# Self and cross attention in one stage: three score slots, one bank for side jobs, another order of side jobs and transfers

### Which function is being tuned?

```python
theta_q = Q * inv_w + phase_bias            # theta_k likewise
sim = cos(theta_q) @ cos(theta_k).T + sin(theta_q) @ sin(theta_k).T
x = x + (softmax(sim / sqrt(128)) @ V) @ Wo + bo
q, k, v = heads(norm(x) @ Wq + bq), heads(ctx @ Wk + bk), heads(ctx @ Wv + bv)
out = softmax(q @ k.T / 4) @ v              # 16 heads of 16
x = x + relu(out @ W1 + b1) @ W2 + b2
e = argmax(norm(x) @ Wr + br)               # one of 8 experts a token
x = x + gate * (gelu(norm(x) @ W1[e] + b1[e]) @ W2[e] + b2[e])
```

### What was edited?

Cross scores have three slots of two banks (0 to 5) in place of two. The lead still uses banks 4 and 5 for its side jobs; in the cross steps all side jobs share bank 7. There a value pair of chunks 2 and 3 is a product by itself, which VectorE adds to a sum in SBUF. In a step the side job stands between the value products and the second score pair, on TensorE as on ScalarE. Two score tiles, two value pairs and the output projection of chunk 1 move from the lead into the steps, and the jobs are dealt out anew over the steps. Keys are loaded by groups of heads in four batches, the first ahead of the first query chunk, the others behind it; the whole-precision copies of keys and queries are stored later. Cut to its core:

```diff
 
-JOBS = ("ss", "den", "wo", "turn", "q", "ct")
...
-    tail = lambda s: ([("den", s, 0)], [("wo", s, 0), ("wo", s, 1)], [("turn", s, 0), ("turn", s, 1)], [("q", s, 0), ("q", s, 1)])
-    lead, parts = [], dict(zip((0, 2, 4, 5), tail(0)))
+    tail = lambda s: [("den", s, 0), ("wo", s, 0), ("wo", s, 1), ("turn", s, 0), ("turn", s, 1), ("q", s, 0), ("q", s, 1)]
+    lead, parts = [], {0: tail(0)[:1], 2: tail(0)[1:3], 4: tail(0)[3:5], 5: tail(0)[5:]}
     for i in range(S_PAIRS):
         lead += scores(1, i) + [("sv", 1, i - 1) if i else ("sv", 0, S_PAIRS - 1)] + parts.get(i, [])
-    lead += scores(2, 0) + [("sv", 1, S_PAIRS - 1), ("den", 1, 0)] + scores(2, 1) + [("sv", 2, 0), ("wo", 1, 0), ("wo", 1, 1), ("sv", 2, 1)]
+    lead += scores(2, 0) + [("sv", 1, S_PAIRS - 1), ("den", 1, 0)]
     steps = [[] for _ in range(STEPS + 2)]
-    for k, part in zip((2, 4), tail(1)[2:]):
-        steps[k] += part
-    for s, at in ((2, (60, 68, 72, 74)), (3, (120, 123, 127, 129))):
-        for k, part in zip(at, tail(s)):
-            steps[k] += part
-    for j in range(2, 2 * S_PAIRS):
-        s, i = 2 + j // S_PAIRS, j % S_PAIRS
-        k = 2 + 15 * j // 2 if s == 3 else 6 + 9 * (j - 2)
-        for back, item in zip((0, 2, 5), scores(s, i) + [("sv", s, i)]):
-            steps[k + back].append(item)
+    for items, at in ((tail(1)[1:], (1, 2, 5, 6, 8, 9)), (tail(2), (61, 70, 71, 76, 77, 79, 80)), (tail(3), (121, 124, 125, 130, 131, 134, 135))):
+        for k, item in zip(at, items):
+            steps[k].append(item)
     for u in range(NQ * NG - 1):
-        steps[MT * (u + 1) + 4].append(("ct", u, 0))
-    number, n = {}, 0
-    for items in [lead] + steps:
-        for item in items:
-            if item[0] in JOBS:
-                number[item] = n
-                n += 1
-    number[("ct", NQ * NG - 1, 0)] = n
-    return lead, steps, number
+        steps[MT * (u + 1) + 3].append(("ct", u, 0))
+    for s, first, last in ((2, 3, 60), (3, 62, 120)):
+        items = [item for i in range(S_PAIRS) for item in scores(s, i) + [("sv", s, i)] if item not in lead]
+        free = [k for k in range(first, last) if not steps[k]]
+        for n, item in enumerate(items):
+            steps[free[n * len(free) // len(items)]].append(item)
+    spot, counts = {}, [0, 0, 0]
+    for item in lead + [item for items in steps for item in items] + [("ct", NQ * NG - 1, 0)]:
+        if item[0] != "sv" or item[1] >= LEAD_UNITS:
+            b = sum(counts) % 2 if item in lead else 2
+            spot[item] = b, counts[b]
+            counts[b] += 1
+    return lead, steps, spot
 
 
...
 
         down_bank = (7, 4)
-        SIDE, O_CROSS, O_SELF = 4, 6, 7
...
 
-            sp.wait_ge(k_stored, 48)
-            sp.wait_ge(v_evac, MT)
-            for later, (h0, h1) in enumerate(((0, HP), (HP, 2 * NG))):
+            def keys(g):
                 for r in range(4):
                     for e in range(2):
-                        sp.dma_start(kst[rows_of(r, e), h0:h1, 0:M], heads(k_parts, r, e, h0, h1)).then_inc(st_k[later], 16)
+                        sp.dma_start(kst[rows_of(r, e), HP * g:HP * (g + 1), 0:M], heads(k_parts, r, e, HP * g, HP * (g + 1))).then_inc(st_k[g], 16)
+
+            sp.wait_ge(k_stored, 32)
+            sp.wait_ge(v_evac, MT)
+            keys(0)
...
             for c in range(NQ):
                 chunk = slice(c * QC, c * QC + QC)
                 sp.wait_ge(q_split, c + 1)
                 for j in range(2):
                     sp.dma_start(q_parts[j, :, chunk].rearrange("(c p) t -> p c t", c=KD), q_hl[:, j]).then_inc(q_stored, 16)
-                sp.dma_start(q_whole[:, chunk].rearrange("(c p) t -> p c t", c=KD), qf).then_inc(q_stored, 16)
-                sp.wait_ge(q_stored, 48 * (c + 2))
+                sp.wait_ge(q_stored, 32 * (c + 1))
                 if c >= 2:
                     sp.wait_ge(c_mm, 2 * MT * NG * (c - 1))
                 for r in range(4):
                     for e in range(2):
                         sp.dma_start(qst[c % 2][rows_of(r, e)], heads(q_parts, r, e, 0, 2 * NG)[:, :, chunk]).then_inc(st_q[c], 16)
+                if c == 0:
+                    keys(1)
+                sp.dma_start(q_whole[:, chunk].rearrange("(c p) t -> p c t", c=KD), qf).then_inc(qw_stored, 16)
+                if c == 0:
+                    keys(2)
+                    keys(3)
...
             pool.wait_ge(k_split, 1)
             for j in range(2):
                 pool.dma_start(k_parts[j].rearrange("(c p) m -> p c m", c=KD), k_hl[:, j]).then_inc(k_stored, 16)
-            pool.dma_start(k_whole.rearrange("(c p) m -> p c m", c=KD), kf).then_inc(k_stored, 16)
+            pool.wait_ge(st_k[1], 128)
+            pool.dma_start(k_whole.rearrange("(c p) m -> p c m", c=KD), kf).then_inc(kw_stored, 16)
...
-                    if i == 0:
+                    if i == 0 and s < LEAD_UNITS:
                         pe.wait_ge(o_evac, s)
+                first, last = (0, NT - 1) if s < LEAD_UNITS else (2 * i, 2 * i + 1)
                 for h in range(2):
                     kt = 2 * i + h
-                    mm = pe.matmul(bank(O_SELF), v_s[:, kt, :], pbuf[:, i % 4, h * QC:h * QC + QC], start=(kt == 0), stop=(kt == NT - 1))
-                mm.then_inc(s_pv, 1)
+                    mm = pe.matmul(bank(b), v_s[:, kt, :], pbuf[:, i % 4, h * QC:h * QC + QC], start=(kt == first), stop=(kt == last))
+                return mm
 
...
-                if kind == "sv":
-                    self_values(s, part)
+                if kind == "sv" and s < LEAD_UNITS:
+                    self_values(O_SELF, s, part).then_inc(s_pv, 1)
                     return
-                n, b = number[item], side_bank(item)
-                if n >= 2:
-                    pe.wait_ge(side_read[n % 2], n // 2)
+                (slot, n), b = spot[item], side_bank(item)
+                if n:
+                    pe.wait_ge(side_read[slot], n)
+                elif slot == 2:
+                    pe.wait_ge(o_evac, LEAD_UNITS)
                 if kind == "ss":
                     mm = self_scores(b, s, part)
+                elif kind == "sv":
+                    mm = self_values(b, s, part)
                 elif kind == "den":
                     pe.wait_ge(acc_ok, s + 1)
                     mm = pe.matmul(bank(b), ones[:, :], acc1, start=True, stop=True)
@@ -648,7 +663,7 @@
                     pe.wait_ge(c_evac, s + 1)
                     for t in range(TPC):
                         mm = pe.transpose(psum[:, b, t * P:t * P + P], oT[:, t * P:t * P + P], ident[:, :])
-                mm.then_inc(side_made[n % 2], 1)
+                mm.then_inc(side_made[slot], 1)
...
@@ -689,13 +704,16 @@
                 if t == 0 and hf == 0:
                     if g == 0:
                         pe.wait_ge(st_q[c], 128)
-                    if c == 0 and g < 2:
+                    if c == 0:
                         pe.wait_ge(st_k[g], 128)
-                if i >= 2:
-                    pe.wait_ge(c_exp, i - 1)
+                if i >= 3:
+                    pe.wait_ge(c_exp, i - 2)
+                elif i == 2:
+                    for item in lead_last:
+                        pe.wait_ge(*read(item))
                 for e in range(2):
                     half = slice(e * SW, (e + 1) * SW)
-                    mm = pe.matmul(bank(2 * hf + e, QC, n), kst[half, HP * g + hf, t * P:t * P + n], qst[c % 2][half, HP * g + hf, :],
+                    mm = pe.matmul(bank(2 * (i % 3) + e, QC, n), kst[half, HP * g + hf, t * P:t * P + n], qst[c % 2][half, HP * g + hf, :],
                                    start=True, stop=True, tile_position=(e * SW, 0))
                 mm.then_inc(c_mm, 1)
...
             for k in range(STEPS + 2):
                 if k < STEPS:
                     c_scores(k, 0)
                 if k >= 2:
                     c_values(k - 2)
+                for item in steps[k]:
+                    side(item)
                 if k < STEPS:
                     c_scores(k, 1)
-                for item in steps[k]:
-                    side(item)
             side(("ct", NQ * NG - 1, 0))
...
             def slot_free(s, i):
 
                 if s or i >= 4:
-                    act.wait_ge(s_pv, S_PAIRS * s + i - 3)
+                    before = S_PAIRS * s + i - 4
+                    if before < S_PAIRS * LEAD_UNITS:
+                        act.wait_ge(s_pv, before + 1)
+                    else:
+                        act.wait_ge(*made(("sv", before // S_PAIRS, before % S_PAIRS)))
                     act.wait_ge(s_acc, (S_PAIRS - 1) * s + max(i - 4, 1) if i >= 4 else (S_PAIRS - 1) * (s - 1) + i + 4)
...
                 elif kind == "turn":
-                    act.wait_ge(q_stored, 48 * (s + 1))
+                    if s:
+                        act.wait_ge(q_stored, 32 * s)
                     ins = act.copy(xT[0][:, part, :], from_pe)
...
                 if k >= 3:
```

(90 more changed lines are left out.)

### What does the profiler show before the change?

One profiled execution on the slowest core, in us unless ns is written; L12 is line 12 of the kernel. 1 busy time (PEld: TensorE's weight loads), 2 busy tenths in 40 slices (PEclk: granted clock), 3 DMA queues, 4 the chain that ended last, 5 costly groups with the idle time before them and its releaser, 6 DMA issues. The chain is left out here.

```text
span 923.8 us, 13130 instructions
## 1 busy us (share of the span) xinstructions
PE 823.2 (89%) x4844; PEld 394.1 (43%) x4845; DVE 295.2 (32%) x794; ACT 568.7 (62%) x816; POOL 115.5 (13%) x91
## 2 busy tenths in 40 slices
PE   2898999799999999999998999998899649999995
PEld 1454644322222232222221111111566539999995
DVE  5936274421110332111152000001154663343332
ACT  1786422488888877888887999998223013333332
POOL 0246520000000000000012000000000022333332
PEclk9999999999999999999998999999899759999998
DMA  9000079350000003100005400000872221111110
GB/s 249 12 0 1 1 201 137 39 92 1 1 1 1 1 1 71 21 1 1 1 1 102 173 1 1 1 1 1 311 245 82 85 97 36 47 46 54 56 52 20
DMA packets 32965, 51.82 MB, mean 56 GB/s; under 512 B 2956, under 2 KB 25616, under 8 KB 32784
## 3 DMA queue, kind: packets, MB, share of 16 engines
q1 hardware_dynamic: 26816, 36.18, 15.6%
q0 software_dynamic: 3408, 11.41, 3.8%
q10 hardware_dynamic: 2688, 3.51, 1.4%
HBM read 37.33 MB, written 14.42 MB: 56 GB/s over the span
## 5 line engine op out<-in xcount | busy, mean ns | idle before, releaser
L1045 ACT ACTIVATE arena<-psum 128x1024 f32<-128x1024 f32 (+1 forms) x416 | 398.0, 1029 | 65.1 <-PE psum L698 64.9
L712 PE MATMUL psum<-arena,vbuf 128*17 128x512 f32 (+1 forms) x1664 | 221.5, 604 | 2.9 <-DVE w1e L1329 2.6
L698 PE MATMUL psum<-w1e,arena 64*128 64x512 f16 (+1 forms) x832 | 154.4, 388 | 31.7 <-ACT arena L1045 26.3
L698 PEld LDWEIGHTS psum<-w1e,arena 64*128 64x128 f16 (+1 forms) x832 | 40.2, 94 | 272.5 <-ACT arena L1045 204.3
L1115 ACT ACTIVATE pbuf<-psum,duo 128x128 f32<-128x128 f32 x176 | 47.9, 383 | 103.6 <-PE psum L870 103.6
L594 PE MATMUL psum<-w1e 128*128 128x512 f16 (+1 forms) x384 | 92.4, 385 | 8.1 <-POOL w1e L446 7.4
L870 PEld LDWEIGHTS psum<-vbuf,duo 128*128 128x128 f32 x704 | 84.3, 197 | 1.0
L870 PE MATMUL psum<-vbuf,duo 128*128 128x128 f32 x704 | 84.6, 280 | 0.0
L880 PE MATMUL psum<-arena,pbuf 128*128 x336 | 76.0, 379 | 0.0
L1329 DVE COPY w1e<-psum 128x512 f32<-128x512 f32 x16 | 11.1, 691 | 192.1 <-PE psum L712 192.1
L880 PEld LDWEIGHTS psum<-arena,pbuf 128*128 128x128 f32 x336 | 62.2, 190 | 7.6
(11 more groups left out here) (204 smaller groups left out, 695.2 us busy)
## 6 DMA issues: line engine op xcount, KB each, us to landing
w1e<-in_w SPq DMA_DIRECT2D x2, 4096.0 KB, 15.2
arena<-in_w SPq DMA_DIRECT2D x8, 1024.0 KB, 12.9
w1e<-q_parts SPq DMA_DIRECT2D x32, 128.0 KB, 5.1
arena<-k_parts SPq DMA_DIRECT2D x8, 300.2 KB, 14.9
res<-in_x SPq DMA_DIRECT2D x4, 512.0 KB, 15.1
q_parts<-duo SPq DMA_DIRECT2D x8, 256.0 KB, 2.5
q_whole<-duo SPq DMA_DIRECT2D x4, 512.0 KB, 3.4
x_rows<-pbuf SPq DMA_DIRECT2D x4, 512.0 KB, 3.6
```

Source lines behind the costliest of these rows:

```text
L698: mm = pe.matmul(bank(2 * hf + e, QC, n), kst[half, HP * g + hf, t * P:t * P + n], qst[c % 2][half, HP * g + hf, :], start=True, stop=True ...
L712: mm = pe.matmul(psum[32 * h:32 * h + VW, O_CROSS, :], vx[0:n, t, hh * VW:(hh + 1) * VW], p_x[(2 * k + h // 2) % 6][0:n, (h % 2) * QC:(h % ...
L1045: act.activation(p_x[i % 6][0:n, :], psum[0:n, 2 * hf:2 * hf + 2, :].rearrange("p b n -> p (b n)"), ACT.Exp, scale=SCORE).then_inc(c_exp, 1)
```

### How fast was the old version?

| what | value |
|---|---|
| time, median of 3 runs | 927.49 us (924.66 to 930.37) |
| profiled execution, its own time | 925.56 us |
| span of its trace | 923.8 us |
| mean granted TensorE clock | 0.967 |
| TensorE (PE) busy | 823.2 us, 89% |
| ScalarE (ACT) busy | 568.7 us, 62% |
| VectorE (DVE) busy | 295.2 us, 32% |
| cross exponentials, L1045 | 416, 398.0 us busy |

### What was predicted before the run?

TensorE was taken to bound the cross steps with side jobs, ScalarE those after. Third slot 10, side job's place 4 and earlier query loads 4 made 18 us off 927.49: 909 us, 8 times in 10 between 899 and 920.

### What happened to the run time?

Faster: a run takes 3.0% less time than it did.

The changed kernel takes 901.20 us, median of 4 runs (898.17 to 901.88), against 928.76 us for the kernel before, run beside it. The ratio is 0.9703, 95% interval 0.9663 to 0.9744: 27.6 us less by the medians.

The account below looks back on a forecast made before the run.

Parts of the forecast that it names:

- That TensorE bounds the steps with side jobs, and loses time there to a lack of slots: Cross steps with side jobs: TensorE is the fuller (48.37 of 50 us), waiting 21.9 us for ScalarE to read score slots.
- Nothing to be won once the side jobs are done and ScalarE is full: Cross steps after the side jobs: ScalarE, busy 49.41 of 50 us, is full, so no time can be saved there.
- The third slot, 10 us: Cross scores while side jobs run: TensorE can run one score pair further ahead, recovering 10 of 14 us of waits.
- The side job's place, 4 us: Side job ahead of second scores: score pairs run back to back, half of 0.17 us for some 50 jobs, 4 us.
- Earlier query loads, 4 us: Start of cross steps: query loads land before TensorE leaves the lead; a 10 us earlier start gives about 4 us net.
- The shorter lead and the sums in SBUF as mere moves: Lead and cross steps: TensorE work leaving the lead only moves; adding values in SBUF is VectorE work off the path.
- The way to the other side, 944 us by waits for the one side bank's readers: Cross steps: TensorE waits for readers of the single side bank, 35 us against the 18; slower by over 1%: 0.06.

### Why was the prediction right, and where its sizes were off?

The kernel became 27.6 us faster (928.76 to 901.20 us); the forecast was 18 us off, 909 us, in a range of 899 to 920 that held the time. The main cause is the third slot for cross scores together with the side job's new place, 21.7 us: with both undone and all else kept the kernel took 922.94 us. That the time lay in the range is in part luck: the third slot gave less than forecast where the side jobs run, a stretch that the forecast put at nothing gave 5 us, and the new place gave over twice its 4 us.

**That TensorE bounds the steps with side jobs, and loses time there to a lack of slots: right.** In steps 10 to 135, where nearly all side jobs stand, the third slot alone saved 6.1 us (305.6 to 299.5 us in the traces). TensorE's wait for ScalarE ahead of the cross scores, from 210 to 680 us, fell from 21.9 to 0.7 us, but that does not give the gain: with slots, place and transfers undone it had already fallen to 12.8 us (150 to 660 us), and the kernel took 928.08 us. Nor does TensorE's busy share, 48.37 of 50 us before and 49.84 after (400 to 450 us): it was 49.87 with two slots and the side job in its old place.

**Nothing to be won once the side jobs are done and ScalarE is full: the step that failed.** The prediction read 49.41 of 50 us of busy time as full and put this stretch at nothing. But these last 72 steps took 136.5 us before and 131.1 in the changed kernel; the third slot alone saved 5.1 us there (136.9 to 131.8 us, in the old order of work). With two slots TensorE waited for ScalarE 30 times there, 7.7 us in all, and the exponentials started 0.95 us apart on average; with three it waited once, 0.2 us, and they started 0.91 us apart.

**The third slot, 10 us: near in size, by luck.** In the old order of work it saved 12.4 us (922.94 to 910.52 us). The forecast looked for all of its 10 us in the steps with side jobs; by the traces 6.1 came from there and 5.1 from the stretch that it had ruled out. The Trainium skill's page "Perfetto Trace Analysis", section "Matmuls", says to rotate independent matmul groups through PSUM banks so that reading one overlaps the next; the traces agree, with 13.2 us of TensorE's waits for exponentials down to 1.0. They add that the depth needed hangs on the order of work: with two slots and the side job ahead of the second scores the kernel took 942.19 us.

**The side job's place, 4 us: mis-sized; measured 9.3 us.** The step put it at half of the 0.17 us that two score pairs back to back save by their busy times, for some 50 jobs. The timelines show 0.11 us for each (two steps take 4.44 in place of 4.55 us), and 76 jobs stand where TensorE is full: 8.4 us, an estimate. The count was too low, and the gap too small by a quarter. The forecast also priced slot and place as if each stood alone. The place pays only on top of the third slot; with two slots it costs 19.3 us (922.94 to 942.19). In a timeline of that kernel ScalarE has used up both score pairs and stands 1.08 us while TensorE does the side job.

**Earlier query loads, 4 us: about right.** Undoing the transfers cost 1.6 us by the medians (4.3 by the ratios) with three slots and the new place, 5.1 (6.6) with two slots and the old place. The loads were issued 3.0 us behind the stores in place of 11.1, as forecast. They did not land before TensorE left the lead: it still waited 1.91 us, where with the old transfers it waited 9.8. Of those 7.9 us of shorter wait 4.2 remain in the stage; part went to the wait for the projection's input that the prediction had named.

**The shorter lead and the sums in SBUF as mere moves: right when taken together.** With slots, place and transfers undone the kernel took 928.08 us, a ratio of 1.0013 (0.9990 to 1.0036). What each of these parts is worth by itself was not tried.

**The way to the other side, 944 us by waits for the one side bank's readers: did not come.** It priced these waits at 35 us. With slots, place and transfers undone, all of TensorE's waits ahead of side jobs came to 8.0 us, against 2.1 before, and the time stayed. That moving the side job without the third slot gave 942.19 us is chance: there TensorE waited for cross exponentials, 36.3 us, and hardly for the side bank.

Undone one on top of the other, the parts gave: 901.2 us with the whole change, 910.5 without the new place, 922.9 without the third slot too, 928.1 without the new transfers too.

### What carries over to other kernels?

Where one engine makes tiles that another reads and also has odd jobs in its program, look at what the reader still holds while an odd job runs: a job longer than the reader's stock needs a third buffer. Here a third paid even at an even pace: where hardly any odd job ran, 72 steps took 131.8 in place of 136.9 us. A busy share of 49.4 of 50 us did not mean that the engine was full, so count what it gets done in a stretch. Price a change of order and a change of buffers together, since either can turn the other's sign: the same order cost 19 us with two slots and saved 9 with three. Where an engine is full, count every place at which its runs of like instructions are cut: 0.11 us a cut, 76 times, makes 8.4 us by estimate, a third of this gain.

### What did the runs show of the hardware?

The code ahead of the lead is the same, yet the lead began at 112.52 us in the profile of before and at 117.28 in that of after. ScalarE's first table load ends its wait at 16.19 against 17.94 us, behind its own issues of parameter loads, one of which took 4.21 us in place of 3.11; and over the first 125 us the granted clock was 0.99 against 0.96. Differences of a few microseconds between two single profiles can come from there, so the stage has to be timed from its own start. Why the issue took longer was not tried.

In the changed kernel TensorE waits 1.91 and 2.78 us at the start of the cross steps, and the granted clock of 150 to 175 us is 0.88 (a mean of time at 2.4 GHz, 1.00, and at 1.2 GHz, 0.50); with the old transfers and 9.8 us of waiting it is 0.80. Where the side jobs run without a gap, from 200 to 500 us, it is 1.00 in every stretch of the changed kernel.

While scores lie ready, ScalarE's exponentials of 128x1024 start 0.903 us apart (median over the last 144 in the changed kernel); with two slots, the side job in its old place, the median is 0.920 and 39 of the 143 distances are 0.97 us or more. The rows still merge those into one busy stretch, which is why ScalarE seemed full.
